# Cross-attention over ten picked rows: one-hot picks, 64-column tiles and an earlier order of loads in the opening

## The chip, the core and the metric

The kernel runs on one core of a Trainium2 chip. The metric is the device time of one execution in microseconds (us); lower is better.

## The reference

For each of 8 batch rows, ten of the 224 rows of `base_hidden` are picked by a score and replaced by cross-attention over 750 context rows, with 16 heads of 32.

```
scores = einsum('bnd,d->bn', base_hidden, score_w[0]) + score_b[0]
_, topk_idx = top_k(scores, 10)
sparse_hidden = take_along_axis(base_hidden, topk_idx[:, :, None], axis=1)
q = sparse_hidden @ Wq.T + bq;  k = scaffold_hidden @ Wk.T + bk;  v = scaffold_hidden @ Wv.T + bv
attn = softmax(q k^T / sqrt(32));  o = attn v
return base_hidden.at[arange(8)[:, None], topk_idx].set(o @ out_w.T + out_b)
```

All data are float32; D is 512.

## The kernel before

Keys and values are never formed. The queries are folded into the key weights (`qk`, a 512-long vector for each of the 160 head and query pairs of a batch row), so logits are context times `qk` (L589), the weighted sum is taken over raw context rows (L608), and the value weights are applied once at the end (`project_values`). A matmul in float32 shows as two passes in the trace, each with a weight load (PEld).

The program is written out by hand for five queues that meet at semaphores. Batch rows 0 and 1 are group 0, rows 2 to 7 group 1. TensorE's order stands at the end of its function, L640 to L671: filler (`keep_warm`, a matmul of ones), `transpose_scores(0)`, filler, `move_idx(0)`, filler, `transpose_picked(0)`, `project_queries(0)`, `fold_keys` (L538), `dot_key_bias(0)` (L569), `logits(0)`, `logits(1)`, `weigh(0)`, `weigh(1)`, then `fold_pairs` (L557) and `dot_key_bias(1)` for group 1, and from there `weigh` and `logits` in turn. Group 1's score transposes, index move, transposes and query projection (L523) are put between the matmuls of `logits(1)`, `weigh(0)` and `weigh(1)`.

VectorE scores each x tile (`score`, L295: two products of 512 columns with a sum), picks eight and then two maxima (`choose_eight`, `choose_rest`, L306 to L322), turns them into row numbers (L330), adds the query bias and spreads the heads on a block diagonal (`spread_queries`, L340), and for each batch row finds the maximum of the logits (L370), a shift for each column (`find_shift`, L377 to L395), subtracts it (L403) and sums the exponentials (L409). ScalarE copies out of PSUM (L234, L241, L251, L264) and takes the exponential (L260). GpSimd writes constants and issues two gathers (one for group 0's 20 rows, a later one for all 80) and the closing scatter of the 80 results.

SyncE's queue (L169 to L194) issues nearly all loads in a fixed order: x tiles 0 and 1, wq, wk, x2 and x3; it then waits for the first gather, and issues context columns 0 and 1, x4 to x7, and context rows 0 and 1, each in a part of 120 lines and one of 5. Later columns are asked for when the logits that used the buffer are done, rows after the weighted sum, each followed by a copy of an x tile to the output; wv and wo come last. ScalarE's queue loads the score weights (broadcast to 112 lines), the score bias and the biases.

## Time and profile before

| | us |
|---|---|
| median of 3 runs (163.14 to 166.14) | 163.26 |
| profiled execution, whole | 162.57 |
| its span, first to last instruction | 160.4 |
| PE busy | 150.5 |
| VectorE (DVE) busy | 83.6 |
| ScalarE (ACT) busy | 22.8 |

The profile is of one execution. PE busy time contains waiting inside the pipeline, and the granted clock says at what speed it ran. A chain "A <- B" is followed back from the last instruction to what released it.

### The profile page before, as it was taken

The page shows a single profiled execution, that of the slowest core. Times are in us where ns is not written, and L with a number is a line of the kernel's source. Part 1 is how long each engine was busy: PE and PEld are TensorE (multiplying, and loading weights), DVE is VectorE, ACT ScalarE, POOL GpSimd, SP SyncE. Part 2 cuts the span into 40 slices and gives each one's busy share as a digit, 9 for nine tenths or more (in the row PEclk, how much of TensorE's full clock was granted, in tenths as well). Part 3 has the DMA queues.
Part 4 walks back from the last instruction along what each step waited for, and adds up shares of the span by engine and source line. Part 5 has one row for each costly group of instructions (what it writes and reads, how often), then busy time and mean ns, then how long its engine had stood idle before and what let it go on. Part 6 is the DMA issues. An engine that isn't in the chain of part 4 may idle for free.

```text
span 160.4 us, 2819 instructions
## 1 busy us (share of the span) xinstructions
PE 150.5 (94%) x1204; PEld 146.1 (91%) x1204; DVE 83.6 (52%) x215; ACT 22.8 (14%) x47; POOL 4.2 (3%) x13
## 2 busy tenths in 40 slices
PE   3879999899989999999999999999999989999990
PEld 3879999899989999999999999999999989998950
DVE  3382030298898905440788808706724740872440
ACT  3000013000021410510021301400500310141100
POOL 3002000000002000000000000000000000000002
PEclk9999965569999999999999999999999999999999
DMA  5998699999999999300699999999999999993001
GB/s 122 297 414 221 218 422 299 254 244 225 214 222 314 357 242 212 120 4 0 189 326 209 310 308 205 215 358 204 237 267 261 219 294 274 354 404 153 6 0 41
DMA packets 5487, 37.05 MB, mean 231 GB/s; under 512 B 850, under 2 KB 850, under 8 KB 2940
## 3 DMA queue, kind: packets, MB, share of 16 engines
q1 hardware_dynamic: 4936, 36.11, 78.2%
q10 hardware_dynamic: 380, 0.40, 1.3%
q0 software_dynamic: 160, 0.37, 0.7%
q8 instruction: 9, 0.15, 0.4%
q14 instruction: 2, 0.02, 0.0%
HBM read 33.04 MB, written 3.83 MB: 230 GB/s over the span
## 4 chain that ended last, share of the span: by engine, by line
PE 74%; DMA 17%; DVE 6%; issue 1%; POOLq 1%; SPq 0%; ACT 0%; DVEq 0%
PE logits_ps L589 26%; PE mix_ps L608 24%; DMA ctx_c<-ctx_cols_dram 12%; PE logits_ps L483 5%; DMA x_sb<-x_dram 4%; PE misc_ps L569 2%; PE logits_ps L635 2%; PE misc_ps L523 2%; PE logits_ps L523 2%; PE mix_ps L538 2%; PE misc_ps L538 2%; PE logits_ps L557 1%; PE mix_ps L557 1%; DVE product L295 1%; PE misc_ps L623 1%
## 5 line engine op out<-in xcount | busy, mean ns | idle before, releaser
L589 PE MATMUL logits_ps<-qk,ctx_c 128*125 128x160 f32 x384 | 55.5, 306 | 0.5 <-DMA ctx_c<-ctx_cols_dram 0.5
L589 PEld LDWEIGHTS logits_ps<-qk,ctx_c 128*125 128x125 f32 x384 | 54.6, 194 | 0.8 <-DMA ctx_c<-ctx_cols_dram 0.8
L608 PE MATMUL mix_ps<-probs,ctx_r 125*128 125x160 f32 x384 | 54.3, 300 | 0.0
L608 PEld LDWEIGHTS mix_ps<-probs,ctx_r 125*128 125x128 f32 x384 | 52.6, 190 | 0.6 <-issue 0.5
L370 DVE TENSOR_REDUCE col_max<-logits_ps 125x160 f32<-125x960 f32 x8 | 9.2, 1154 | 26.2 <-PE logits_ps L589 26.2
L409 DVE TENSOR_REDUCE prob_sum<-probs 125x160 f32<-125x960 f32 x8 | 14.6, 1830 | 4.0 <-ACT probs L260 4.0
L264 ACT ACTIVATE mix<-mix_ps 128x320 f32<-128x320 f32 x16 | 7.0, 439 | 64.8 <-PE mix_ps L608 64.8
L483 PE MATMUL logits_ps<-ones 128*128 128x128 f32 x90 | 13.3, 315 | 2.5 <-DVE row_base L438 2.5
L483 PEld LDWEIGHTS logits_ps<-ones 128*128 128x128 f32 x90 | 12.6, 226 | 2.5 <-POOL row_base_i L207 2.5
L260 ACT ACTIVATE probs<-probs 125x480 f32<-125x480 f32 x16 | 9.3, 604 | 36.1 <-DVE probs L403 36.1
L295 DVE CUSTOM_DVE_ANT_0 product<-x_sb,score_w_sb 112x512 f32<-112x512 f32 x16 | 10.0, 686 | 3.9 <-DMA score_w_sb<-score_w_dram 3.6
L403 DVE TENSOR_TENSOR probs<-logits_ps,shift 125x480 f32<-125x480 f32 x16 | 9.8, 652 | 0.3
L360 DVE COPY key_dot<-misc_ps 125x160 f32<-125x160 f32 (+1 forms) x4 | 1.8, 487 | 9.7 <-PE misc_ps L569 9.7
L340 DVE TENSOR_TENSOR q_diag<-misc_ps,bias_sb 32x40 f32<-32x40 f32 x8 | 1.6, 195 | 7.6 <-PE misc_ps L523 7.6
L340 DVE TENSOR_TENSOR q_diag<-logits_ps,bias_sb 32x120 f32<-32x120 f32 x8 | 2.2, 279 | 5.2 <-PE logits_ps L523 5.1
L390 DVE COPY all_max<-all_max 32x5 f32<-32x5 f32 x24 | 3.9, 162 | 0.8
L569 PE MATMUL misc_ps<-q_diag,key_rep 128*125 128x80 f32 (+1 forms) x16 | 3.8, 401 | 0.5 <-ACT qk L251 0.5
L384 DVE COPY quad_max<-quad_max 32x5 f32<-32x5 f32 x24 | 3.8, 160 | 0.8
L569 PEld LDWEIGHTS misc_ps<-q_diag,key_rep 128*125 128x125 f32 x16 | 3.2, 256 | 0.9 <-issue 0.7
L538 PE MATMUL mix_ps<-q_diag,wk_sb 128*128 128x80 f32 x16 | 3.9, 425 | 0.0
L538 PE MATMUL misc_ps<-q_diag,wk_sb 128*128 128x80 f32 x16 | 3.8, 421 | 0.0
L414 DVE RECIPROCAL inv_sum<-misc_ps 128x320 f32<-128x320 f32 x1 | 2.2, 2158 | 3.2 <-PE misc_ps L576 3.2
(79 smaller groups left out, 84.8 us busy)
## 6 DMA issues: line engine op xcount, KB each, us to landing
ctx_c<-ctx_cols_dram SPq DMA_DIRECT2D x8, 1500.0 KB, 14.6
ctx_r<-ctx_rows_dram SPq DMA_DIRECT2D x8, 1440.0 KB
x_sb<-x_dram SPq DMA_DIRECT2D x8, 448.0 KB, 13.0
out_dram<-x_sb SPq DMA_DIRECT2D x8, 448.0 KB, 14.3
wq_sb<-wq_dram SPq DMA_DIRECT2D x1, 1024.0 KB, 8.5
wk_sb<-wk_dram SPq DMA_DIRECT2D x1, 1024.0 KB, 10.9
wv_sb<-wv_dram SPq DMA_DIRECT2D x1, 1024.0 KB, 15.7
wo_sb<-wo_dram SPq DMA_DIRECT2D x1, 1024.0 KB, 17.4
```

The lines of the kernel that those rows point to most:

```text
L260: nc.scalar.activation(part, part, ACT.Exp, scale=SCALE).then_inc(exp_done, 1)
L264: nc.scalar.activation(mix[:, 2 * half:2 * half + 2, :, b * TOPK:(b + 1) * TOPK], mix_ps[half][:, 0:2 * HQ].rearrange("p (t h q) -> p t h ...
L295: nc.vector.tensor_tensor_reduce(out=products[j][:, :], in0=x_sb[:, b, j, :], in1=score_w_sb[:, :], scale=1.0, scalar=0.0, op0=ALU.mult, o ...
L370: nc.vector.tensor_reduce(col_max[0:S_P, :], tiles(n).rearrange("p k t c -> p c k t"), AX.XY, ALU.max)\
L403: nc.vector.tensor_tensor(probs[n][:, k * BANK_T:(k + 1) * BANK_T, :], tiles(n)[:, k, :, :], shift[:, :].unsqueeze(1).broadcast_to([S_P, B ...
L409: nc.vector.tensor_reduce(prob_sum[:, b, :], probs[n][:, :, :].rearrange("p t c -> p c t"), AX.X, ALU.add)\
L483: nc.tensor.matmul(logits_ps[1][:, 1, 0:P], ones[:, :], ones[:, :], start=True, stop=True)
L523: last = nc.tensor.matmul(q_to[:, k * nq:(k + 1) * nq], wq_sb[:, t, e * P:(e + 1) * P], picked_T[g][:, t, b0 * TOPK:b1 * TOPK], start=(t = ...
L538: last = nc.tensor.matmul(fold_ps[u % 4][:, k * w:(k + 1) * w], wk_sb[:, e, step * P:(step + 1) * P], q_diag[0][:, e, :, :, :].rearrange(" ...
L569: last = nc.tensor.matmul(key_ps[g][e // 2][0:S_P, (e % 2) * w:(e % 2 + 1) * w], key_rep[:, e, :], q_diag[g][:, e, :, :, :].rearrange("p b ...
L589: last = nc.tensor.matmul(logits_ps[n][0:S_P, t // BANK_T, (t % BANK_T) * HQ:(t % BANK_T + 1) * HQ], ctx_c[n][:, f, t, :], qk[:, b, f, :], ...
L608: last = nc.tensor.matmul(mix_ps[half][:, f * HQ:(f + 1) * HQ], ctx_r[n][:, t, c:c + P], probs[n][:, t, :], start=(t == 0), stop=(t == S_T ...
```

## The change

Group 0's rows are no longer gathered. The picked row numbers are spread over 112 lines by a matmul with ones, compared with each line's own row number (`one_hot`), and the rows are picked out of the x tiles in SBUF by matmuls of 32 columns by 112 lines, in two halves, copied by ScalarE and VectorE, and joined and transposed by matmuls with a constant `regroup`. One gather of 80 rows is left; `choose_eight(1)` and `choose_rest(1)` go ahead of `find_max(0)`, and its index move into `logits(1)`.

The weights of `join_rows`, `project_queries` and `fold_keys` are cut into tiles of 64 columns that write two halves of the lines; `fold_keys` runs both head halves of a step into one bank, so that ScalarE copies each of its four steps once. `dot_key_bias` makes 32 lines in place of 125, and the biased maximum is built on 32 lines by 5 instead of 125 by 160. The heads are spread with two instructions a half (bias, then `head_mask`) instead of four, which also makes the memsets of `q_diag` needless. The score weights come as one line and are spread by a matmul; the score bias is added ahead of the transposes. `logits_by_step` runs over the four key steps outermost, so that it can begin when the first is copied.

On SyncE the wait for the gather goes, x tiles stand between wq, wk and the context columns, wv, wo and five of the eight x copies go ahead of context columns 4, and context rows come in one load of 128 lines, three of them zero.

```diff
-WARM_SCORES, WARM_CHOICE, WARM_GATHER = 11, 14, 18
-CTX_MAIN = 120
+WARM_SCORES, WARM_CHOICE, WARM_N = 9, 7, 128
+FIRST = GROUPS[0][1]
+PART = 32
+TILE = 64
+EARLY_COPIES = 5
...
-                sp.dma_start(ctx_r[n][0:CTX_MAIN, :, :], ctx_rows[b, 0:CTX_MAIN, :, :]).then_inc(ctx_r_in[n], 16)
-                sp.dma_start(ctx_r[n][CTX_MAIN:S_P, :, :], ctx_rows[b, CTX_MAIN:S_P, :, :]).then_inc(ctx_r_in[n], 16)
+                sp.dma_start(ctx_r[n][:, :, :], ctx_rows[b, :, :, :]).then_inc(ctx_r_in[n], 16)
...
             load_x(*GROUPS[0])
             sp.dma_start(wq_sb[:, :, :], wq).then_inc(wq_in, 16)
+            load_x(2, 3)
             sp.dma_start(wk_sb[:, :, :], wk).then_inc(wk_in, 16)
-            load_x(GROUPS[1][0], GROUPS[1][0] + 2)
-            sp.wait_ge(gathered[0], 16)
+            load_x(3, 4)
             load_cols(0, 0)
+            load_x(4, B)
             load_cols(1, 1)
-            load_x(GROUPS[1][0] + 2, B)
             load_rows(0, 0)
             load_rows(1, 1)
             for b in range(B):
                 sp.wait_ge(x_in[b], 16)
             sp.wait_ge(logits_done, 1)
             load_cols(2, 0)
-            for b in range(2, B):
-                if b + 1 < B:
-                    sp.wait_ge(logits_done, b)
-                    load_cols(b + 1, (b + 1) % 2)
-                sp.wait_ge(mix_ready[1], b - 1)
-                load_rows(b, b % 2)
-                copy_x(b - 2)
-            copy_x(B - 2)
-            copy_x(B - 1)
+            sp.wait_ge(logits_done, 2)
+            load_cols(3, 1)
+            sp.wait_ge(mix_ready[1], 1)
+            load_rows(2, 0)
+            sp.wait_ge(mix_ready[1], 2)
+            load_rows(3, 1)
             sp.dma_start(wv_sb[:, :, :], wv).then_inc(wv_in, 16)
             sp.dma_start(wo_sb[:, :, :], wo).then_inc(wo_in, 16)
+            for b in range(EARLY_COPIES):
+                copy_x(b)
+            sp.wait_ge(logits_done, 3)
+            load_cols(4, 0)
+            for b in range(5, B):
+                sp.wait_ge(logits_done, b - 1)
+                load_cols(b, b % 2)
+                sp.wait_ge(mix_ready[1], b - 2)
+                load_rows(b - 1, (b - 1) % 2)
+                copy_x(EARLY_COPIES + b - 5)
+            sp.wait_ge(mix_ready[1], B - 2)
+            load_rows(B - 1, (B - 1) % 2)
...
-            act.dma_start(score_w_sb[:, :], score_w.broadcast_to([X_P, D])).then_inc(score_w_in, 16)
-            act.dma_start(score_b_sb[:, :], score_b.broadcast_to([GB, 1])).then_inc(score_b_in, 16)
+            act.dma_start(score_row[:, :], score_w).then_inc(score_w_in, 16)
+            act.dma_start(score_b_sb[:, :], score_b.broadcast_to([X_P, 1])).then_inc(score_b_in, 16)
             act.dma_start(bias_sb[:, :, :], in_bias).then_inc(bias_in, 16)
+
+            def copy_score_w():
+                act.wait_ge(score_w_ps_done, 1)
+                nc.scalar.activation(score_w_sb[:, :], score_w_ps[0:X_P, :], ACT.Copy).then_inc(score_w_done, 1)
+
+            def copy_parts():
+                act.wait_ge(parts_ps_done, 1)
+                nc.scalar.activation(parts[:, 0:D // 2], parts_ps[0], ACT.Copy).then_inc(parts_done, 1)
...
+            copy_score_w()
+            copy_parts()
             copy_queries(0)
-            copy_fold(0)
+            copy_fold()
...
             def choose_eight(g):
...
+                dve.wait_ge(scored, 2 * b1)
+                nc.vector.tensor_scalar(biased_scores[:, :, b0:b1], scores[:, :, b0:b1], score_b_sb[:, 0:1], None, ALU.add)\
+                    .then_inc(topk_step, 1)
                 dve.wait_ge(scores_T, g + 1)
-                link(nc.vector.tensor_scalar(
...
+            def mark_rows():
+                dve.wait_ge(idx_spread, 1)
+                nc.vector.tensor_tensor(
+                    one_hot[:, :, :, 0:TOPK],
+                    idx_ps.rearrange("p (b q) -> p b q", b=FIRST).unsqueeze(2).broadcast_to([X_P, FIRST, 2, TOPK]),
+                    row_name[:, :, :].unsqueeze(3).broadcast_to([X_P, FIRST, 2, TOPK]), ALU.is_equal).then_inc(hot_done, 1)
+
+            def copy_parts():
+                dve.wait_ge(parts_ps_done, 2)
+                nc.vector.tensor_copy(parts[:, D // 2:D], parts_ps[1]).then_inc(parts_done, 1)
+
+            def move_idx():
+                dve.wait_ge(idx_moved, 1)
+                nc.vector.tensor_copy(row_idx[:, :], row_idx_ps).then_inc(idx_ready, 1)
 
             def spread_queries(g):
                 b0, b1 = GROUPS[g]
                 nb = b1 - b0
                 for half in range(2):
...
+                    es = slice(2 * half, 2 * half + 2)
                     dve.wait_ge(q_ps, 2 * g + half + 1)
...
+                    nc.vector.tensor_tensor(
+                        q_sb[g][:, es, :, :], query_ps[g][half][:, 0:2 * nb * TOPK].rearrange("p (t b q) -> p t b q", t=2, b=nb),
+                        bias_sb[:, 0, es].unsqueeze(2).unsqueeze(3).broadcast_to([P, 2, nb, TOPK]), ALU.add).then_inc(q_biased, 1)
+                    dve.wait_ge(q_biased, 2 * g + half + 1)
+                    nc.vector.tensor_tensor(
+                        q_diag[g][:, es, :, :, :].rearrange("p t b h q -> p (t b) h q"),
+                        q_sb[g][:, es, :, :].rearrange("p t b q -> p (t b) q").unsqueeze(2).broadcast_to([P, 2 * nb, HPT, TOPK]),
+                        head_mask[:, :].unsqueeze(1).unsqueeze(3).broadcast_to([P, 2 * nb, HPT, TOPK]), ALU.mult)\
+                        .then_inc(q_done, 1)
...
             def find_shift(b):
...
+                dve.wait_ge(key_dot_done, 1 if b < GROUPS[0][1] else 2)
                 dve.wait_ge(max_step, at + 6)
+                nc.vector.tensor_tensor(biased_max[:, :], all_max[:, :], key_dot[:, b, :], ALU.add).then_inc(max_step, 1)
+                dve.wait_ge(max_step, at + 7)
+                nc.vector.tensor_tensor(head_shift[0:QUAD, :], key_dot[:, b, :], biased_max[:, :], ALU.subtract)\
+                dve.wait_ge(max_step, at + 8)
+                    nc.vector.tensor_copy(head_shift[q * QUAD:(q + 1) * QUAD, :], head_shift[0:QUAD, :]).then_inc(shift_spread, 1)
+                dve.wait_ge(shift_spread, 3 * b + 3)
+                nc.vector.transpose(shift[:, :].rearrange("p (k c) -> p k c", c=QUAD),
+                                    head_shift[:, :].unsqueeze(2).broadcast_to([P, CB, QUAD])).then_inc(shift_done, 1)
...
+            dve.wait_ge(score_w_done, 1)
+            dve.wait_ge(score_b_in, 16)
             score(0)
             score(1)
...
             choose_eight(0)
             choose_rest(0)
...
+            mark_rows()
+            copy_parts()
+            score(2)
+            score(3)
             dve.wait_ge(bias_in, 16)
...
+            nc.vector.tensor_copy(key_rep[:, :, :], bias_sb[:, 1, :].unsqueeze(2).broadcast_to([P, DT, QUAD]))\
                 .then_inc(key_rep_done, 1)
+            dve.wait_ge(mask_done, 1 + HPT)
             spread_queries(0)
+            score(4)
             copy_key_dot(0)
...
+            for b in range(5, B):
                 score(b)
+            choose_eight(1)
+            choose_rest(1)
             find_max(0, 0)
+            move_idx()
             find_shift(0)
             subtract_max(0, 0)
...
             find_max(1, 1)
...
             find_shift(1)
...
+            def spread_score_w():
+                pe.wait_ge(score_w_in, 16)
+                nc.tensor.matmul(score_w_ps[0:X_P, :], ones[0:1, 0:X_P], score_row[:, :], start=True, stop=True)\
+                    .then_inc(score_w_ps_done, 1)
...
+            def spread_idx():
+                pe.wait_ge(idx_diag_done, 1)
+                nc.tensor.matmul(idx_ps, ones[0:FIRST, 0:X_P], idx_diag[0:FIRST, 0, 0:FIRST * TOPK], start=True, stop=True)\
+                    .then_inc(idx_spread, 1)
+
+            def pick_rows():
+                pe.wait_ge(hot_done, 1)
+                for half in range(2):
+                    for b in range(FIRST):
+                        for j in range(2):
+                            at = (2 * b + j) * PART
+                            last = nc.tensor.matmul(parts_ps[half][at:at + PART, :], one_hot[:, b, j, :],
+                                                    x_sb[:, b, j, half * (D // 2):(half + 1) * (D // 2)],
+                                                    start=True, stop=True)
+                    last.then_inc(parts_ps_done, 1)
+
+            def join_rows():
+                pe.wait_ge(regroup_done, 2 * FIRST + 1)
+                pe.wait_ge(parts_done, 2)
+                for t in range(DT):
+                    for j in range(P // TILE):
+                        last = nc.tensor.matmul(picked_ps[0][j * TILE:(j + 1) * TILE, t * FIRST * TOPK:(t + 1) * FIRST * TOPK],
+                                                parts[:, t * P + j * TILE:t * P + (j + 1) * TILE],
+                                                regroup[:, :, :].rearrange("p b q -> p (b q)"), start=True, stop=True)
+                last.then_inc(picked_T_ps, 1)
...
             def project_queries(g):
                 b0, b1 = GROUPS[g]
                 nq = (b1 - b0) * TOPK
                 if g:
...
+                    pe.wait_ge(idx_ready, 1)
                 pe.wait_ge(picked_T_done, g + 1)
                 for half in range(2):
...
                     for k in range(2):
                         e = 2 * half + k
                         for t in range(DT):
...
+                            for j in range(P // TILE):
+                                c = e * P + j * TILE
+                                last = nc.tensor.matmul(query_ps[g][half][j * TILE:(j + 1) * TILE, k * nq:(k + 1) * nq],
+                                                        wq_sb[:, t, c:c + TILE], picked_T[g][:, t, b0 * TOPK:b1 * TOPK],
+                                                        start=(t == 0), stop=(t == DT - 1), skip_group_check=True)
                     last.then_inc(q_ps, 1)
...
+            def logits_by_step(b, n, copied, between):
+                pe.wait_ge(ctx_c_in[n], (b // 2) * 16 + 16)
+                for f in range(DT):
+                    for done in copied:
+                        pe.wait_ge(done, f + 1)
+                    for t in range(S_T):
+                        if f * S_T + t in between:
+                            between[f * S_T + t]()
+                        last = nc.tensor.matmul(
+                            logits_ps[n][0:S_P, t // BANK_T, (t % BANK_T) * HQ:(t % BANK_T + 1) * HQ],
+                            ctx_c[n][:, f, t, :], qk[:, b, f, :], start=(f == 0 and t % BANK_T == 0), stop=(f == DT - 1),
+                            skip_group_check=True)
...
-            pe.wait_ge(consts_done, 4)
-            pe.wait_ge(vec_consts, 3)
+            pe.wait_ge(vec_consts, 1)
+            spread_score_w()
             keep_warm(WARM_SCORES)
+            pe.wait_ge(consts_done, 6)
             transpose_scores(0)
             keep_warm(WARM_CHOICE)
-            move_idx(0)
-            keep_warm(WARM_GATHER)
-            transpose_picked(0)
-            keep_warm(2)
+            spread_idx()
+            pick_rows()
+            keep_warm(1)
+            join_rows()
             pe.wait_ge(wq_in, 16)
             project_queries(0)
             pe.wait_ge(wk_in, 16)
             fold_keys()
             dot_key_bias(0)
-            pe.wait_ge(qk_done, QK_UNITS)
-            logits(0, 0, {})
-            logits(1, 1, {2: lambda: transpose_scores(1)})
-            weigh(0, 0, {4: lambda: move_idx(1)})
-            weigh(1, 1, {12: lambda: transpose_picked(1), 18: lambda: project_queries(1)})
+            logits_by_step(0, 0, [qk_done], {20: lambda: transpose_scores(1)})
+            pe.wait_ge(key_rows_done, DT)
+            logits(1, 1, {8: move_idx})
+            weigh(0, 0, {})
+            weigh(1, 1, {12: transpose_picked, 18: lambda: project_queries(1)})
             fold_pairs()
             dot_key_bias(1)
-            pe.wait_ge(low_copied, QK_STEPS)
-            pe.wait_ge(high_copied, QK_STEPS)
-            logits(2, 0, {})
+            logits_by_step(2, 0, [low_copied, high_copied], {})
             logits(3, 1, {})
...
-        "ctx_rows": ctx.reshape(B, S_P, S_T, D),
+        "ctx_rows": np.concatenate([ctx.reshape(B, S_P, S_T, D), np.zeros((B, P - S_P, S_T, D), ctx.dtype)], axis=1),
```

## Rows read from the trace of the kernel before

**Rows 1.** The page: busy time by engine, and two lines of its 40 slices.
```profile
PE 150.5 (94%) x1204; PEld 146.1 (91%) x1204; DVE 83.6 (52%) x215; ACT 22.8 (14%) x47; POOL 4.2 (3%) x13
...
PEclk9999965569999999999999999999999999999999
DMA  5998699999999999300699999999999999993001
```

**Rows 2.** The chain in order of time: start us, us, what.
```profile
12.79 4.21 PE logits_ps L483 x36
...
18.00 3.65 PE misc_ps L523 x32
...
30.99 8.53 PE logits_ps L589 x48
...
59.15 3.52 PE logits_ps L523 x32
...
68.34 1.82 PE misc_ps L569 x8
70.16 13.04 PE logits_ps L589 x96
...
109.31 20.03 DMA ctx_c<-ctx_cols_dram
```

**Rows 3.** Timeline: start us, us, engine line op out<-in xcount [idle before <-releaser].
```profile
2.47 4.77 PEld L483 LDWEIGHTS logits_ps<-ones 128*128 128x128 f32 x22 [2.47 <-POOL row_base_i L207]
...
6.15 0.69 DVE L295 CUSTOM_DVE_ANT_0 product<-x_sb,score_w_sb 112x512 f32<-112x512 f32 x1 [3.58 <-DMA score_w_sb<-score_w_dram]
...
7.80 0.69 DVE L295 CUSTOM_DVE_ANT_0 product<-x_sb,score_w_sb 112x512 f32<-112x512 f32 x1 [0.33 <-DMA x_sb<-x_dram]
...
9.63 0.44 DVE L306 TENSOR_SCALAR score_rows<-misc_ps,score_b_sb 2x224 f32<-2x224 f32 x1 [0.52 <-PE misc_ps L489]
...
12.26 0.23 DVE L322 SCALAR_TENSOR_TENSOR idx_diag<-top_idx,row_base,own_batch 2x20 f32<-2x20 uint32 x1
...
17.39 0.24 ACT L234 ACTIVATE picked_T<-misc_ps 128x80 f32<-128x80 f32 x1 [13.91 <-PE misc_ps L508]
...
43.66 1.22 DVE L403 TENSOR_TENSOR probs<-logits_ps,shift 125x480 f32<-125x480 f32 x2
...
45.94 1.14 PEld L608 LDWEIGHTS mix_ps<-probs,ctx_r 125*128 125x128 f32 x8
```

**Rows 4.** Stretches, PE alone: window, its length, PE busy (passes), PEclk, DMA share, GB/s.
```profile
18.00:21.10 3.10, 3.10 (x30) 1.00 0.91 356
21.20:34.70 13.50, 13.02 (x58) 0.50 1.03 307
...
150.10:152.40 2.30, 2.30 (x128) 1.00 0.03 7
```

**Rows 5.** Stretches, all engines; the last three numbers are PEclk, DMA share, GB/s.
```profile
17.40:25.20 7.80, 7.80 (x54) 7.80 (x54) 1.56 (x8) 1.15 (x5) 0.00 (x0) 0.74 0.95 376
12.60:15.60 3.00, 3.00 (x28) 2.98 (x28) 0.47 (x2) 0.00 (x0) 1.11 (x1) 1.00 0.95 249
40.20:47.40 7.20, 7.12 (x53) 6.88 (x51) 6.57 (x23) 1.17 (x2) 0.00 (x0) 1.00 1.00 216
25.20:32.60 7.40, 6.92 (x31) 6.73 (x31) 1.54 (x5) 1.51 (x5) 0.00 (x0) 0.50 1.06 263
```

**Rows 6.** DMA issues: out<-in engine op xcount, KB each, median us to landing.
```profile
score_w_sb<-score_w_dram ACTq DMA_DIRECT2D x1, 224.0 KB, 5.3
...
out_dram<-y_sb,row_idx POOLq DMA_INDIRECT x1, 2.6
```

**Rows 7.** Groups by shape: line engine op xcount | busy us, mean ns | idle before.
```profile
L395 DVE TENSOR_TENSOR shift<-key_dot,max_rows 125x160 f32<-125x160 f32 x8 | 2.6, 325 | 0.3
...
L241 ACT ACTIVATE qk<-logits_ps 128x480 f32<-128x480 f32 x2 | 1.1, 571 | 1.2 <-PE logits_ps L557 1.2
...
L431 DVE TENSOR_TENSOR y_sb<-logits_ps,out_b_sb 80x256 f32<-80x256 f32 x2 | 0.8, 420 | 2.1 <-PE logits_ps L635 2.1
```

More of the change, by code:

```diff
@@ L501, in move_idx, with transpose_picked @@
+            def move_idx():
+                pe.wait_ge(idx_diag_done, 2)
+                for k, (b0, b1) in enumerate(GROUPS):
+                    last = nc.tensor.matmul(row_idx_ps, idx_diag[0:b1 - b0, k, :], ones[0:b1 - b0, 0:1],
+                                            start=(k == 0), stop=(k == 1))
                 last.then_inc(idx_moved, 1)
-            def transpose_picked(g):
-                nq = GROUPS[g][1] * TOPK
-                picked_ps = misc_ps[1] if g == 0 else logits_ps[0][:, 0, :]
-                pe.wait_ge(gathered[g], 16)
+            def transpose_picked():
+                pe.wait_ge(gathered, 16)
+                pe.wait_ge(shifted, 2)
@@ L525, in project_queries @@
                     last.then_inc(q_ps, 1)
             def fold_keys():
[L528 to L541 removed]
+                w = HC * FIRST
@@ new lines, in fold_keys @@
+                for half in range(2):
+                    pe.wait_ge(q_done, half + 1)
+                    for step in range(QK_STEPS):
+                        for e in range(2 * half, 2 * half + 2):
+                            for j in range(P // TILE):
+                                c = step * P + j * TILE
+                                last = nc.tensor.matmul(fold_ps[step][j * TILE:(j + 1) * TILE, e * w:(e + 1) * w],
+                                                        wk_sb[:, e, c:c + TILE],
+                                                        q_diag[0][:, e, :, :, :].rearrange("p b h q -> p (b h q)"),
+                                                        start=True, stop=True)
+                        if half:
+                            last.then_inc(qk_ps, 1)
```

224 lines of the change are left out of this document (96 added, 128 removed).

## The prediction

> **What bounds the kernel now.** I read the page first: TensorE (PE) is busy 94% of the span, but its granted clock reads 6, 5, 5, 6 tenths in four slices around 20 to 36 us, so part of that busy time is slow work [rows 1]. The chain in order of time [rows 2] says which PE work matters. From 70.16 us on it is a string of blocks of 6.52 us, one of L589 (logits) and one of L608 (weighted sum) for each batch row, with one gap: a context tile that was asked for at 109.31 and landed at 129.34, when PE had just run dry. The change leaves the arithmetic of these blocks alone. What it can win lies ahead of 70.16: an opening of 31 us in which no logit is made, then 39 us to the end of the first two rows. The timeline of the opening [rows 3] shows its links: score weights (6.15), second x tile (7.80), choice of rows (9.63 to 12.49), a gather during which PE runs filler to 17.0, and then four PE stages of narrow matmuls.
>
> Two views price these stages. By the clock view [rows 4] PE is busy 3.10 of 3.10 us from 18.0 on at a clock of 1.00 (2.4 GHz), and at 0.50 (1.2 GHz) from 21.2 to 34.7: it fell while PE never rested (128-column weight loads for 20 moving columns) and rose 3.8 us after the 160-column logits began. By the DMA view [rows 5] x loads (112 lines of 4 KB) move at 249 to 263 GB/s, context columns (128 lines) at 376, and context rows (120 lines and 5) at 216 with the engines 100% busy.
>
> **The change, in the order of time** (us of the profiled span; "was" is the old time).
>
> *Scores.* Before, the 224 KB broadcast landed 5.3 us after its issue at 0.75 and the first score began at 6.15 [rows 3, 6]. Now one line of 2 KB lands. No row shows such a load; from below the closing scatter landed in 2.6 us, from above the broadcast in 5.3 [rows 6]. I take 2.6, as one line is the lightest of these: 3.4. PE spreads it in two passes of 512 columns at half clock; a warm pass of 128 took 217 ns there (4.77 us over 22 [rows 3]), so 2 x 0.85 = 1.7, and ScalarE copies 512 columns in 0.6 (480 took 571 ns [rows 7]): 5.8. The second x tile loses 0.23 MB of competition, 0.8 us: 7.0. Two scores of 1.25 end at 8.4 (was 9.11). With 5.3 for the line it is 11.0, 1.9 later than before.
>
> *Choice.* The bias add on 2 x 224 (0.44) becomes one on 4 columns (0.1) ahead of the transposes; the rest, 2.42 from there to 12.49 [rows 3], now reads PSUM, 2.75: 8.4 + 0.2 + 0.35 + 2.75 = 11.7 (was 12.49).
>
> *Picks in place of the gather.* Was: 12.49 to 17.63, when the transposed rows were copied [rows 3]. Now: spread 0.3; one_hot 0.3; 16 passes of 256 columns in 32-column tiles. The trace has such tiles: 128 passes of 80 columns in 2.30 us [rows 4], 18 ns each where 80 columns at the rate of L589 (136 ns for 160 [rows 2]) would need 68. So four run at once, and 16 passes take 1.1 with hops. VectorE copies the second half in 0.42 (256 columns [rows 7]); the join is 16 passes of 64-column tiles, 0.5 to 0.9; the copy 0.24. Sum with hops 3.3: 15.0.
>
> *Projection and fold with 64-column tiles.* No row has them. Bounds: two overlap fully, 57 / 2 = 28 ns a pass (with 128 columns 3.65 / 32 = 114 ns [rows 2]), or not at all, 57. The nearest rows, the 32-column tiles, overlap fully, so I take 28: 64 passes 1.9 us (was 3.65), from 15.05 to 16.95. Now VectorE's order matters: score(2) and score(3) stand ahead of spread_queries(0), and score(3) waits for an x tile that SP asks for behind wq, x2 and wk. At 376 for 128 lines and at 262 for x: x1 7.0, wq 9.8, x2 11.55, wk 14.35, x3 16.1. Score(3) ends at 17.35 and the spread starts at 17.5, 0.5 after q. It costs 0.6 a half (0.2 for the bias, 0.33 for 160 columns by L395 [rows 7]): 18.1 and 18.7. By then PE has idled and done narrow work, so I take half clock: 64 fold passes of 80 columns, 133 ns each and two at once: 18.2 to 22.5 (20.4 at full clock). Key bias, 8 passes in 32-column tiles: 0.3 (its like at 68.34 took 1.82). **Logits(0) start at 22.8 (was 30.99).**
>
> *Then the loads bound it.* Behind x3 come c0, x4 to x7 and c1, 1.75 us for each x, 4.1 for each context tile (1.54 MB at 376): c0 20.2, x4 21.95, x7 27.2, c1 31.3. Logits(0) reach their 21st group at 28.2; x7's score, bias add and transposes are done at 29.0, so logits(0) end near 30 and logits(1), which need c1, run from 31.3 to 38.2. VectorE: choice(1) 29.0 to 31.6, maximum to 32.8; then move_idx waits for PE's ninth group of logits(1) and ends at 33.95, with find_shift(0) queued behind it; the shift takes 2.4, and from there to the first weighted sum it was 2.28 (43.66 to 45.94 [rows 3]). **Weigh(0) at 38.6 (was 45.94).** With logits(0) at either clock this moves by under 0.5, as c1 sets it.
>
> *Second weighted sum.* 38.6 + 6.52 = 45.15; + 6.52 + 0.3 transposes + 1.9 projection (was 3.52 [rows 2]) = 53.9; pair folds 4.0 as before; key bias 0.4 (was 1.82): **logits(2) at 58.3, was 70.16: 11.85 saved.** The one gather left runs from 34 and is used at 48; the old first one had PE wait 4.21 [rows 2]. VectorE's second spread, 1.0 us, lies beside the last quarter of the sum, 1.63.
>
> *Steady state and end.* Context rows come in one load of 128 lines, 2.4% more bytes. At 376 a batch row needs 4.1 + 4.2 + 1.8 = 10.1 us of DMA in 13.04, so the late tile, 0.55 us of PE, goes. Next late is c4, now queued behind r3, wv, wo and five copies: 53.9 + 4.2 + 5.6 + 9.2 (2.29 MB at 249) + 4.1 = 77.0, wanted at 58.3 + 19.6 = 77.9. Each shift gets two adds of 5 columns in place of two of 160 (325 ns): 0.3 us a row of VectorE beside PE work, worth nothing. The removed memsets lay under VectorE's wait of 3.58 [rows 3]. From 150.1 on nothing changes.
>
> **Sum.** 11.85 + 0.55 = 12.4 off a span of 160.4: 148.0. The profiled execution took 162.57, 2.17 outside the span: 150.2. The median of the runs, 163.26, is 0.4% above it: **150.8 us**.
>
> A rule that speaks against one term: by the rows above context rows move at 216 GB/s in 120 lines and columns at 376 in 128 [rows 5]. The Trainium skill ("DMA: Bandwidth & Descriptors", section "Why a DMA increments its semaphore by 16 and not by 1") says that a transfer runs on the largest number of engines up to 16 that divides its lines: 15 for 120, 16 for 128. By that count alone the new load gains one part in 15, and the sum would be 152.5 (first rival). No run here shows yet which it is.
>
> **Rivals.**
> *Rows no faster.* The row loads keep their pace but for one more engine in 15: 230 GB/s, 6.8 us each. For it: the engines read 100% busy at 216. Against: 376 for the columns. r1 lands at 44.9, wanted at 45.15; c4 at 53.9 + 6.8 + 5.6 + 9.2 + 4.1 = 79.6, 1.7 late: 152.5.
> *64-column tiles don't overlap.* For it: no row has them. Against: 32-column tiles do. Projection to 18.7, fold 64 x 133 ns, logits(0) at 27.5, weigh(0) at 41.8, and 1.8 more for the second projection: 5.0 later, 155.8.
> *The stream of inputs hides the gain.* The opening is then one queue of loads: all of the 7.9 MB between x1 and c1 move at 263 GB/s, the rate of x [rows 5], and take 30.0: c1 at 37.0, 5.7 later, 156.5. For it: DMA reads 9 in most slices [rows 1]. Against: 376 for the columns, on the same queue and in the same opening.
> *Slower: the clock stays low.* Fillers shrink from 45 matmuls to 17, and the new opening breaks PE's work at the choice, the one-hot, the copies and the spread. If the 0.50 of 21.2 to 34.7 lasts through logits(0), logits(1) and weigh(0), each costs 13.0 instead of 6.5 (3.8 us at half clock cost the old logits(0) 2.0: 8.53 [rows 2]): weigh(0) ends at 62.5 instead of 45.15, 168 us. It passes the old time if the clock is still at half near 52 us. For it: it fell while PE was busy throughout. Against: it rose 3.8 us into the logits and never fell again [rows 1, 4].
> *Loads faster than priced:* c1 3 us sooner, 147.8.
>
> **Numbers.** Forecast 0.60, rows no faster 0.10, tiles 0.09, stream 0.09, clock 0.05, faster loads 0.07. The range goes from 146, below the faster loads, to 157, past tiles and stream, and leaves out the clock and the tails. A measurement of this kernel tells about 2% from no change: below 160.0 is faster, 0.90; within, the tails of tiles and stream, 0.05; slower the clock, 0.05.
>
> **What would show it.** Right: picked_T copied by 15, VectorE waiting for x at score(3), 64-column passes near 28 ns, L589 beginning near 22.8, PE waiting for c1 near 30, rows at over 350 GB/s, no wait for c4 or c7. Wrong: passes at 57 ns, a clock of 0.5 well past 30 us, score weights after 7 us, PE idle near 77 us.

## The result, and the profile after

| | before | after |
|---|---|---|
| median of 10 runs each, us | 163.4 (161.94 to 166.46) | 157.3 (154.46 to 160.06) |
| ratio, 95% interval | | 0.9554 (0.9492 to 0.9617) |
| profiled execution, us | 162.57 | 156.98 |
| its span, us | 160.4 | 155.2 |
| logits(0), weigh(0), logits(2) begin | 30.99, 45.94, 70.16 | 24.17, 45.44, 65.54 |

Faster by 4.5%, as forecast in sign, where 7.6% was forecast. The median is 157.3 against 150.8, 0.3 us above the upper end of the range; the ratio, applied to the 163.26 that the forecast began from, gives 156.0, inside it. The ratios are of the fast executions of each kernel and the medians of all of them; the changed kernel's ran from 153.5 to 160.1 us, and the profiled one, 156.98, stands near their middle but is not among the fast. The last row of the table says where to look. Logits(0) gained 6.8 us, 0.8 of which was left at weigh(0) (45.94 is the start of its first weight load; read so, after has 45.14, and 45.44 is where the chain puts it): the loss lies between them. What the span kept, 5.2 us, came mostly behind weigh(0): from there to logits(2) it was 24.2 us and is 20.1 to 20.4.

The page of after, lines as in [rows 1]:

```profile
PE 141.0 (91%) x1274; PEld 133.5 (86%) x1274; DVE 81.1 (52%) x213; ACT 22.9 (15%) x45; POOL 4.8 (3%) x24
...
PEclk9999569996599999999999999999999999999999
DMA  5799999999949371999999898499595064000001
```

PE's share of busy time fell, and PEclk now has two dips, at 16 to 23 and 35 to 43 us, where before it had one. The chain of after in order of time, as [rows 2]:

```profile
7.10 27.63 DMA ctx_c<-ctx_cols_dram
...
34.87 3.45 PE logits_ps L692 x16
38.31 0.62 PE misc_ps L589 x4
38.94 6.50 PE logits_ps L692 x32
45.44 9.78 PE mix_ps L709 x72
...
57.17 2.01 PE logits_ps L613 x64
...
65.54 6.71 PE logits_ps L678 x48
72.25 6.52 PE logits_ps L692 x48
```

The opening of the chain no longer runs over VectorE and PE. Behind the issues on SyncE it is one transfer, c1, issued at 7.10 and landed at 34.73, with logits(1) behind it at 34.87: the opening has become a matter of loads. The timeline shows what waited (in brackets the idle time ahead and who ended it), as [rows 3]:

```profile
2.21 2.01 PE L549 MATMUL mix_ps<-score_row,ones 1*112 1x512 f32 x2 [2.21 <-DMA score_row<-score_w_dram]
...
7.71 0.69 DVE L335 CUSTOM_DVE_ANT_0 product<-x_sb,score_w_sb 112x512 f32<-112x512 f32 x1 [5.34 <-DMA score_b_sb<-score_b_dram]
...
16.95 0.24 ACT L275 ACTIVATE picked_T<-misc_ps 128x80 f32<-128x80 f32 x1 [1.71 <-PE misc_ps L581]
...
17.34 3.61 PE L613 MATMUL logits_ps<-picked_T,wq_sb 128*64 128x20 f32 x64 [0.42 <-ACT picked_T L275]
18.16 0.69 DVE L335 CUSTOM_DVE_ANT_0 product<-x_sb,score_w_sb 112x512 f32<-112x512 f32 x1 [1.22 <-DMA x_sb<-x_dram]
...
24.61 0.69 DVE L335 CUSTOM_DVE_ANT_0 product<-x_sb,score_w_sb 112x512 f32<-112x512 f32 x1 [3.07 <-DMA x_sb<-x_dram]
...
34.87 3.45 PE L692 MATMUL logits_ps<-qk,ctx_c 128*125 128x160 f32 x16 [2.04 <-DMA ctx_c<-ctx_cols_dram]
```

And windows of after, as [rows 5] (the last three numbers: PEclk, DMA share, GB/s):

```profile
17.34:20.95 3.61, 3.61 (x68) 3.61 (x70) 1.89 (x7) 0.00 (x0) 0.00 (x0) 0.50 0.99 364
...
20.00:29.00 9.00, 9.00 (x125) 8.79 (x124) 4.87 (x17) 1.43 (x4) 0.00 (x0) 0.87 1.03 272
29.80:36.00 6.20, 2.66 (x19) 2.37 (x19) 4.85 (x17) 0.00 (x0) 0.00 (x0) 1.00 1.01 386
...
35.00:43.00 8.00, 8.00 (x36) 7.65 (x37) 3.74 (x15) 0.66 (x2) 1.10 (x1) 0.57 1.00 418
...
36.10:42.90 6.80, 6.80 (x28) 6.45 (x27) 3.46 (x14) 0.56 (x1) 1.10 (x1) 0.50 1.01 423
```

Four things are to be seen. The stretch of context rows, with columns c2 behind them (the last two windows), moves 418 to 423 GB/s where rows moved at 216; from 35.0 to 39.7, which by the bytes is rows alone, it moves 428. The x tiles (20 to 29) still move at 272. PE is idle for over half of 29.80 to 36.00, and right after that its clock is at the lower level, 1.2 GHz, for 6.8 us. So logits(1) came 3.6 us later than forecast and then took 10.57 us to weigh(0). From 72.25 on there is no wait for a DMA, as forecast.

### The profile page after: what moved, and what is told of

Its sections match the earlier page's. It is cut to its first block, busy times and chain, and to the rows that moved or that the text cites. A ratio compares the mean times of both kernels' runs of the same rounds, so it can differ in the third digit from the quotient of the medians.

```text
span 155.2 us, 2968 instructions
## 1 busy us (share of the span) xinstructions
PE 141.0 (91%) x1274; PEld 133.5 (86%) x1274; DVE 81.1 (52%) x213; ACT 22.9 (15%) x45; POOL 4.8 (3%) x24
## 4 chain that ended last, share of the span: by engine, by line
PE 75%; DMA 18%; SPq 4%; issue 1%; POOLq 1%; DVE 0%
PE mix_ps L709 34%; PE logits_ps L692 27%; DMA ctx_c<-ctx_cols_dram 18%; PE logits_ps L678 4%; SPq L181 3%; PE logits_ps L736 2%; PE logits_ps L647 1%; PE logits_ps L613 1%; PE mix_ps L647 1%; PE misc_ps L724 1%; POOLq L58 1%; PE logits_ps L724 1%; PE misc_ps L665 0%; SPq L174 0%; PE misc_ps L589 0%
## 5 line engine op out<-in xcount | busy, mean ns | idle before, releaser
L692 PE MATMUL logits_ps<-qk,ctx_c 128*125 128x160 f32 x288 | 43.4, 313 | 2.0 <-DMA ctx_c<-ctx_cols_dram 2.0
L692 PEld LDWEIGHTS logits_ps<-qk,ctx_c 128*125 128x125 f32 x288 | 42.3, 199 | 2.3 <-issue 2.3
L678 PE MATMUL logits_ps<-qk,ctx_c 128*125 128x160 f32 x96 | 13.7, 301 | 0.0
L678 PEld LDWEIGHTS logits_ps<-qk,ctx_c 128*125 128x125 f32 x96 | 13.1, 188 | 0.5 <-issue 0.4
L544 PEld LDWEIGHTS logits_ps<-ones 128*128 128x128 f32 x34 | 5.9, 265 | 2.0 <-issue 1.9
L544 PE MATMUL logits_ps<-ones 128*128 128x128 f32 x34 | 6.4, 360 | 0.0
L613 PE MATMUL logits_ps<-picked_T,wq_sb 128*64 128x20 f32 (+1 forms) x128 | 5.7, 249 | 0.4 <-ACT picked_T L275 0.4
L613 PEld LDWEIGHTS logits_ps<-picked_T,wq_sb 128*64 128x64 f32 x128 | 5.5, 182 | 0.7 <-issue 0.7
L254 POOL DMA_INDIRECT out_dram<-y_sb,row_idx x1 | 0.9, 922 | 111.6 <-DVE y_sb L488 111.6
L450 DVE COPY head_shift<-head_shift 32x5 f32<-32x5 f32 x24 | 3.9, 163 | 0.8
L556 PE MATMUL misc_ps<-ident,biased_scores 112*2 112x112 f32 (+1 forms) x4 | 0.7, 258 | 3.8 <-DVE biased_scores L348 3.8
L549 PE MATMUL mix_ps<-score_row,ones 1*112 1x512 f32 x2 | 2.0, 1106 | 2.2 <-DMA score_row<-score_w_dram 2.2
```

The costliest lines, as they stand in the source:

```text
L544: nc.tensor.matmul(logits_ps[1][:, 1, 0:WARM_N], ones[:, :], ones[:, 0:1].broadcast_to([P, WARM_N]), start=True, stop=True)
L613: last = nc.tensor.matmul(query_ps[g][half][j * TILE:(j + 1) * TILE, k * nq:(k + 1) * nq], wq_sb[:, t, c:c + TILE], picked_T[g][:, t, b0 * ...
L678: last = nc.tensor.matmul(logits_ps[n][0:S_P, t // BANK_T, (t % BANK_T) * HQ:(t % BANK_T + 1) * HQ], ctx_c[n][:, f, t, :], qk[:, b, f, :], ...
L692: last = nc.tensor.matmul(logits_ps[n][0:S_P, t // BANK_T, (t % BANK_T) * HQ:(t % BANK_T + 1) * HQ], ctx_c[n][:, f, t, :], qk[:, b, f, :], ...
```

## The experiments

Each run is given beside the kernel before on the same chip: the ratio of the two, with its interval; the changed kernel's own is 0.9554 (0.9492 to 0.9617). Run against run, the ratios are compared.

**Rows in 120 lines again.**

```diff
-                sp.dma_start(ctx_r[n][:, :, :], ctx_rows[b, :, :, :]).then_inc(ctx_r_in[n], 16)
+                sp.dma_start(ctx_r[n][0:120, :, :], ctx_rows[b, 0:120, :, :]).then_inc(ctx_r_in[n], 16)
+                sp.dma_start(ctx_r[n][120:S_P, :, :], ctx_rows[b, 120:S_P, :, :]).then_inc(ctx_r_in[n], 16)
...
```

> The 125 row lines again in 120 and 5, everything else as changed. My theory (the shape of 120 lines is what made the rows slow): the stretch from 35 to 43 us goes back from 400 to 454 GB/s to the neighbourhood of 216, r0 and r1 land 3 to 5 us later, weigh(1) or logits(2) begins by a wait for a DMA again, and the time rises by 0.5 to 3 us, to 158 to 160. Rival (the rows came faster because nothing else stood in the queue beside them): the stretch stays above 350 GB/s and the time stays at 157.3 within 0.7.

Measured: 164.16 us (163.24 to 167.16), ratio 1.0095 (1.0033 to 1.0157). All of the gain is gone. The stretch in which the rows load, as a window of this kernel, then its DMA view:

```profile
34.00:43.00 9.00, 4.52 (x16) 4.23 (x16) 2.03 (x5) 0.00 (x0) 0.00 (x0) 0.51 1.01 216
```

```profile
DMA packets 186, 1.94 MB, mean 216 GB/s; under 512 B 26, under 2 KB 26, under 8 KB 28
```

The DMA view of the changed kernel from 35 to 43 us, whose window stands above:

```profile
DMA packets 326, 3.34 MB, mean 418 GB/s; under 512 B 41, under 2 KB 41, under 8 KB 56
```

The 16 engines are full in both (share 1.01 and 1.00), and the packets are alike, 10.4 and 10.2 KB. But one takes 16 x 9.0 x 1.01 / 186 = 0.78 us of an engine here and 16 x 8.0 / 326 = 0.39 there. A busy share of 1.0 was no sign that the bytes could not come faster. The chain of this kernel says where the time went:

```profile
6.89 31.45 DMA ctx_c<-ctx_cols_dram
...
38.48 4.60 PE logits_ps L693 x16
...
50.27 9.78 PE mix_ps L710 x72
...
77.12 14.71 DMA ctx_c<-ctx_cols_dram
```

Of the 6.8 us between the two profiles 4.8 are there at weigh(0), 50.27 against 45.44: c1, which is asked for ahead of the rows, landed at 38.34 in place of 34.73, and logits(1) took 11.79 us to weigh(0). Most of the rest is logits(4), which waited for c4 until 91.87, so here the loads reach into the steady state too. How much of c1's delay the rows made is not shown: with rows in 128 lines its landing differed by 2.6 us between profiles (below). My expectation was too small (158 to 160).

**The old kernel with 128-line rows alone, and with 128-line rows and x.** The same load line in the kernel before; for the second, x padded with zero rows to 256 rows a batch.

> The kernel before with one part of the change alone: context rows in one load of 128 lines. My theory (with the old opening the loads are not the bound; only the late tile, 0.55 us of PE, waits for rows): the time falls by 0.3 to 1.0 us, the old weigh(0) stays near 46 us. Rival (the rows were worth 7 us in the changed kernel because they are worth that anywhere): the time falls by 4 us or more.

> The kernel before with both loads in 128 lines, context rows and x, and its old opening with the gather. My theory (the shapes of the loads pay only where the loads are the bound, which the new opening made them): the second x tile lands sooner and the first choice ends 0.5 to 1 us sooner, so the time falls by 1 to 2 us. Rival (most of what the change and the 128 lines of x bring is loading, not the opening): it falls by 5 us or more.

Measured: 162.25 (161.69 to 163.59), ratio 0.9949 (0.9910 to 0.9988), and 162.36 (161.91 to 163.54), ratio 0.9998 (0.9950 to 1.0047). The first is my theory's 0.8 us. The second misses the expected 1 to 2 us: x was there, but the first score waited until 6.88 for the broadcast weights, so the choice ended no sooner than before. Neither shape is worth more than a microsecond with the old opening, and rows in 128 lines are worth 5.4%, some 9 us, with the new one (0.9554 against 1.0095). The gain belongs to the pair.

**x in 128 lines, in the changed kernel.**

```diff
-    x_pairs = x.rearrange("b (p j) d -> p b j d", j=2)
+    x_pairs = x_pad.rearrange("b (p j) d -> p b j d", j=2)
...
-        x_sb = sb("x_sb", [X_P, B, 2, D])
+        x_sb = sb("x_sb", [P, B, 2, D])
...
```

> The x tiles are padded with rows of zeros to 256 rows a batch and so land in 128 lines of 4 KB instead of 112 (14% more bytes of x); the gather still reads the unpadded x. In the changed kernel the stretch of x4 to x7 moved 254 to 294 GB/s, and c1, the last transfer that logits(1) waits for, landed at 34.87 us. Theory A (112 lines load the transfer's engines unevenly, as 120 did with the rows): the x stretch rises to 350 GB/s or more, c1 lands at 32 us or sooner, logits(1) begins there, and the time falls by 1 to 3 us, to 154.5 to 156.5. Theory B (the lines are no limit here, bytes are): c1 lands 1 to 2 us later, near 36, and the time stays within 1 us of 157.3 or rises by 1.

Measured: 152.8 us (150.37 to 153.43), ratio 0.9328 (0.9232 to 0.9424), an interval clear of the changed kernel's. More bytes, and 2.3% less time, some 4 us. Window and timeline:

```profile
20.00:29.00 9.00, 9.00 (x130) 8.79 (x129) 4.75 (x16) 1.64 (x4) 0.00 (x0) 0.69 1.03 426
```

```profile
33.22 2.34 PE L692 MATMUL logits_ps<-qk,ctx_c 128*125 128x160 f32 x16
```

The window moves 426 GB/s in place of 272 at the same DMA share (x4 to x7 load sooner here, and 17 to 23 us, where they stand by the bytes, moves 411), and logits(1) follow logits(0) with no wait: c1 landed at 29.0. So 112 lines are slow too.

**Three runs on c1's landing.** c1 was asked for in two halves by key step, with logits(1) in that order; the rows were held back until c1 had landed; the wait for the bias of the scores was moved behind the first two scores.

```diff
-            load_cols(1, 1)
+            sp.dma_start(ctx_c[1][:, 0:2, :, :], ctx_cols[1, :, 0:2, :, :]).then_inc(c1_half, 16)
+            sp.dma_start(ctx_c[1][:, 2:4, :, :], ctx_cols[1, :, 2:4, :, :]).then_inc(ctx_c_in[1], 16)
...
```

> c1 is asked for in two halves by key step, and logits(1) runs its steps in that order, so that its first half can begin with the first half of c1. Theory A (c1's landing sets logits(1), and the idle time before it is what lets the clock fall): the first half lands at 32 to 33 us instead of 34.87, logits(1) begins there, the clock stays up or falls for less time, weigh(0) begins at 41 to 44 instead of 45.44, and the time falls by 1 to 4 us. Theory B (the last lines of a transfer come late whatever is asked for, and the clock falls in any case): the first half lands at 32 to 33, PE waits again for the second in the middle, the clock is at half for most of logits(1), weigh(0) begins at 45 to 46, and the time is 157 within 1.

```diff
+            sp.wait_ge(ctx_c_in[1], 16)
             load_rows(0, 0)
```

> SyncE asks for context rows 0 and 1 only when c1 has landed. In after, 10.2 MB had moved when c1 landed though only 8.9 MB stood ahead of it and with it in the queue. Theory A (the rows behind c1 share the engines' or the memory's rate with it): c1 lands 2 to 3 us sooner, near 32, logits(1) begin there. Theory B (each DMA engine works off its own list in order, and c1 ends with the engine that lags): c1 lands at 34.9 as before within 0.5 us, and rows 0 land about 3 us later, still ahead of weigh(0).

```diff
-            dve.wait_ge(score_b_in, 16)
             score(0)
             score(1)
+            dve.wait_ge(score_b_in, 16)
```

> The wait for the score bias stands behind the first two scores instead of ahead of them. Scores then begin with the weights and x0, near 5.5 us instead of 7.71, end near 8.9 instead of 10.3, and the picks, the projection and logits(0) come about 1 us sooner. Theory A (c1 sets weigh(0)): logits(1) still begin when c1 lands, 34.9, and the time is within 0.5 us of after. Theory B (the opening's chain of scores and picks sets it): about 1.3 us shorter.

Measured: halves 155.15 us (153.09 to 156.66), ratio 0.9479 (0.9396 to 0.9562), which overlaps the changed kernel's: in its profile weigh(0) begins at 43.91, 1.5 sooner, but the time alone doesn't settle it. PE did not wait for c1 there but for the scores of x4 to x7:

```profile
33.52 0.35 PE L558 MATMUL misc_ps<-ident,biased_scores 112*6 112x112 f32 x2 [2.79 <-DVE biased_scores L350]
33.71 5.11 PE L685 MATMUL logits_ps<-qk,ctx_c 128*125 128x160 f32 x24
```

The 24 passes from 33.71 are the last 8 of logits(0) and the first 16 of logits(1). Rows late 157.73 (157.22 to 158.35), ratio 0.9656 (0.9574 to 0.9738): c1 landed at 37.4, no sooner for being alone and later than both theories said. Logits(0) began at 27.5 there, so that opening was behind before the edit could act. Bias late 157.84 (156.45 to 159.14), no ratio: the first score began at 5.37 in place of 7.71, and logits(1) still waited for c1 until 35.51. So the bias cost nothing there; c1 covered it. In four profiles whose queue is the same up to c1 (the changed kernel, bias late, wv and wo late, rows late) it landed at 34.73, 35.37, 36.64 and 37.37. The windows of the second run show how a transfer ends when nothing stands behind it:

```profile
30.00:33.00 3.00, 3.00 (x24) 2.99 (x22) 2.95 (x10) 0.00 (x0) 0.00 (x0) 1.00 1.00 318
33.00:34.00 1.00, 0.23 (x2) 0.00 (x0) 0.67 (x3) 0.00 (x0) 0.00 (x0) 1.00 0.75 254
34.00:35.00 1.00, 0.03 (x1) 0.03 (x2) 0.88 (x5) 0.00 (x0) 0.00 (x0) 1.00 0.27 99
35.00:36.00 1.00, 1.00 (x9) 0.99 (x10) 0.60 (x3) 0.00 (x0) 0.00 (x0) 1.00 0.10 38
36.00:37.40 1.40, 0.42 (x4) 0.18 (x2) 1.33 (x6) 0.00 (x0) 0.00 (x0) 0.85 0.04 17
```

The share falls from 1.00 over four microseconds, as it would if the engines finish one by one and c1 has landed only when the last has. What moved behind 33.0, at the 318 GB/s before it, would have been done at 34.3; the uneven end cost some 3 us. In the changed kernel the ones that finish early go on with the rows, which is the next thing to read: by 35.00 its SyncE queue (q1; packets, MB, share) had moved 9.98 MB, though only 8.84 MB stood in it up to c1 (eight x tiles of 448 KB, wq and wk of 1024, c0 and c1 of 1500). With the rows held back q1 had moved just these 8.84 MB when c1 landed.

```profile
q1 hardware_dynamic: 1693, 9.98, 91.7%
```

**Clock: fillers where PE idles.**

```diff
-            logits_by_step(0, 0, [qk_done], {20: lambda: transpose_scores(1)})
+            def fill_and_transpose():
+                keep_warm(6)
+                transpose_scores(1)
+
+            logits_by_step(0, 0, [qk_done], {20: fill_and_transpose})
+            keep_warm(9)
```

> Adds filler matmuls where PE idles in the profile of after: 6 ahead of transpose_scores(1) (PE idle 29.85 to 31.4 us) and 9 between logits(0) and logits(1) (idle 32.9 to 34.87). Theory A (the pause before c1 lets the granted clock fall, at 36.1, and logits(1) run at half clock): logits(1) take 6.9 us in place of 10.3, the clock row stays at 1.0 from 23 us on, the span is about 3 us shorter, 152. Theory B (the clock falls because of the narrow work of the whole opening, whatever stands in the pause): logits(1) still take about 10 us, span unchanged within 0.5.

Measured: 155.43 us (155.04 to 156.39), ratio 0.9534 (0.9450 to 0.9618), so by its time not apart from the changed kernel. Its window and timeline:

```profile
36.00:43.00 7.00, 7.00 (x55) 6.81 (x54) 4.25 (x15) 0.70 (x2) 1.10 (x1) 1.00 1.01 427
```

```profile
36.18 2.33 PE L692 MATMUL logits_ps<-qk,ctx_c 128*125 128x160 f32 x16
...
43.61 0.65 PE L709 MATMUL mix_ps<-probs,ctx_r 125*128 125x160 f32 x3 [0.18 <-ACT probs L298]
```

The clock stays at 1.00, and logits(1) to weigh(0) take 7.43 us in place of 10.57. So the second dip cost 3.1 in the profile of the changed kernel. Of these 1.3 were lost again: the last filler ended just ahead of logits(1), which began that much later than in the changed kernel.

Other profiles bear on this. Two had no wait ahead of logits(1), x in 128 lines and 128-column tiles, and took 7.4 and 7.3 us to weigh(0) with the clock at 1.00. Three had the wait without fillers: bias late took 9.2, rows late 8.9, wv and wo late 9.2, so there the dip cost 1.5 to 1.8. In the last two the clock had stood at 1.00 through the whole opening, and fell all the same behind the wait. This is the one with wv and wo late:

```profile
36.77 4.08 PE L692 MATMUL logits_ps<-qk,ctx_c 128*125 128x160 f32 x16 [2.29 <-DMA ctx_c<-ctx_cols_dram]
...
45.95 0.78 PE L709 MATMUL mix_ps<-probs,ctx_r 125*128 125x160 f32 x4 [0.18 <-ACT probs L298]
```

```profile
PEclk9999999997899999999999999999999999999999
```

**128-column tiles again** (`TILE = 128`).

> join_rows, project_queries and fold_keys with 128-column weights in place of two tiles of 64, all else as in after. If 64-column tiles overlap: first projection 3.65 us at full clock or 7 at half (3.6 in after, at half), fold about 7 us at half clock (3.2 in after), second projection 3.65 instead of 2.0. Theory A (c1 hides the first group's part): only the second projection's 1.6 us and what passes c1 (logits(0) starting 5 us later end near 38 instead of 32.9, 2 to 3 us) are lost: 3 to 5 us longer. Theory B (tiles gain nothing): time as after within 0.5 us.

Measured: 161.04 us (159.57 to 161.58), ratio 0.9877 (0.9794 to 0.9959), clear of the changed kernel's. Its chain:

```profile
17.08 6.99 PE logits_ps L613 x32
24.07 1.81 PE mix_ps L626 x8
...
56.73 1.67 PE mix_ps L709 x12
58.41 3.52 PE logits_ps L613 x32
```

32 passes of 128 columns take 6.99 us at half clock where 64 of 64 took 3.61, and 3.52 at full clock where they took 2.01, 31 ns each. Two tiles do run at once, and it shows in the time: 3.2% between the two ratios.

**Late wv, wo and copies.** Their issues moved back to the end of SP's list.

> Undoes the early loads of wv and wo and the early copies of five x tiles: they stand at the end of the queue as before the change. Theory A (these were moved only for their place and bring nothing, as c4 was not waited for either way): the time stays at 157.3 within 0.7, with wv landing ahead of its first use. Rival (they took the shared queue's time from the stream of the last batches): the time rises by over 1 us, with a wait for a DMA in the last blocks or before the output projection.

Measured: 158.24 us (156.29 to 159.14), ratio 0.9673 (0.9592 to 0.9755). The intervals overlap, and the profile has no wait for a DMA after logits(1); weigh(0) began at 45.95, which is ahead of anything that this edit moves. Nothing shows that these early issues bring or cost anything.

**Both late loads taken away, then the clock too.** x in 128 lines and the bias wait moved, without and with three more fillers (`WARM_SCORES, WARM_CHOICE = 10, 9`).

> The changed kernel with x in 128 lines (which took the wait for c1 away) and the wait for the bias of the scores moved behind the first two scores. With the late loads alone removed, the chain began with that bias, which landed at 7.4 us. Theory A (now the opening is the path, so that wait counts): scores begin at 5.4 instead of 7.67, the choice ends 1 to 2 us sooner, weigh(0) begins at 38.6 to 39.7 instead of 40.65, the time is 151 to 152. Theory B (another load or VectorE's scores of x4 to x7 is late next, as in the run that moved this wait alone): weigh(0) stays within 0.5 of 40.65 and the time at 152.8 within 0.7.

> The same with one more filler matmul ahead of the scores' transposes and two more beside the choice. Theory A (the idle stretches of PE in the opening are what lets the clock fall): the clock stays at 1.00 through picks, projection and fold, which then take 2.0 and 2.2 us instead of 3.6 and 4.3, weigh(0) begins near 36 to 37.5, the time is 148.5 to 150. Theory B (it falls in the narrow matmuls themselves, with PE busy, as it did in the kernel before): projection and fold still take 3 to 4 us each, weigh(0) within 0.7 us of the run without the added fillers.

Measured: 149.58 us (149.22 to 150.52), ratio 0.9167 (0.9077 to 0.9257), and 148.91 (147.95 to 151.10), ratio 0.9077 (0.8964 to 0.9190). The edit of the bias, worth nothing while c1 was late, counts now: weigh(0) begins at 40.65 with x in 128 lines alone and at 37.45 in the first run, sooner than either theory said. Of these 3.2 us 1.7 are there when the choice ends (11.73 against 13.41). The rest goes with the clock, which stood at 0.50 from 12.0 to 25.6 us in the one profile and from 14.5 to 21.3 in the other; nothing shows that the edit did that. The two kernels' intervals overlap narrowly. Timeline and PEclk of the second:

```profile
15.22 2.05 PE L613 MATMUL logits_ps<-picked_T,wq_sb 128*64 128x20 f32 x64 [0.42 <-ACT picked_T L275]
17.21 0.77 PE L626 MATMUL mix_ps<-q_diag,wk_sb 128*64 128x80 f32 x16
...
29.55 2.41 PE L692 MATMUL logits_ps<-qk,ctx_c 128*125 128x160 f32 x16 [0.48 <-DMA ctx_c<-ctx_cols_dram]
...
37.05 0.65 PE L709 MATMUL mix_ps<-probs,ctx_r 125*128 125x160 f32 x3 [0.18 <-ACT probs L298]
```

```profile
PEclk9999999999999999999999999999999999999999
```

The clock is at 1.00 throughout this profile, and the projection took 2.05 us in place of 3.61. Yet weigh(0) came only 0.4 sooner than without the fillers, as logits(1) wait for c1 again: with the opening short enough, the loads are the bound once more. Both of these kernels are clear of the changed one, and the second is 9.2% under the kernel before. The two can't be told apart by their intervals. Nor did fillers alone decide the clock: the run with late wv and wo had the changed kernel's opening and stood at 1.00 from 15 to 35 us in its profile.

## Why the forecast was right in sign and too large in size

The span was forecast at 148.0 and measured at 155.2, 7.2 apart. By its own steps: logits(1) began behind c1 at 34.87 (31.3 forecast), 3.57; from logits(1) to weigh(0) 10.57 us (7.3), 3.27; from weigh(0) to logits(2) 20.1 (19.7), 0.4; from there on 89.7, as forecast.

*The step that failed is "Then the loads bound it": c1 at 31.3.* The bound was named rightly, and the mean rate too: SyncE's queue moved 9.98 MB by 35.00, 285 GB/s, and 8.84 MB at that rate would be 31.0 us. What I left out is that a transfer, as the windows with the rows held back read, has landed when its slowest engine is done. 9.98 - 8.84 = 1.1 MB of rows had gone ahead of it by then, which is 2.9 us at the 386 GB/s of that stretch and 3.9 at the mean; 3.57 were missed. I had put c1's bytes behind x's, one after the other, as one queue with one speed. The run with rows held back bears this out by its end, which cost some 3 us, though c1 came no sooner there. The one with x in 128 lines shows what lifts it: not less unevenness (1.3 MB of rows had gone ahead of c1 at 29.0) but more speed. Why the engines end unevenly is open.

*The second failure stands in one clause:* "With logits(0) at either clock this moves by under 0.5". That weighed the clock before the wait for c1 and not after it. PE idled from 32.9 to 34.87 as forecast ("PE waiting for c1 near 30"), and the clock was at half from 36.1 to 42.9. The filler run puts that at 3.1 us in this profile, and the other profiles with the wait at 1.5 to 1.8. It does not come in every execution: two of the changed kernel's twelve had a mean clock of 1.000 and took 154.46 and 154.72 us. My rival of the clock had the right mechanism but the old dip prolonged, 168 us; what came was a second dip, behind a new wait. The rival nearest in time was the stream of inputs, 156.5, but with c1 at 37.0 by a slow c1. In this profile only x was that slow (272 GB/s); the rest was c1's uneven end and the clock. With wv and wo late, and with rows late, c1 landed at 36.6 and 37.4, as late as that rival said.

*Scores.* The line of score weights was there at 2.21 (3.4 forecast) and their copy done at 4.86 (5.8). I had read passes of 217 ns in the old opening as half clock; the granted clock there, from 2.5 to 7.3 us, is 1.00, so what slowed them is open. The two passes of the spread took 2.01 us (1.7). But I gave no price to the 0.4 KB of bias beside it, now spread over 112 lines and waited for ahead of the first score: it landed at 7.5, 6.2 us after its issue. Scores ended at 10.2 (8.4). The cost was hidden behind c1, as the run with the wait moved shows; with x in 128 lines it was 1.7 us by the end of the choice.

*Picks, projection, fold.* From the choice to picked_T copied took 3.7 us (3.3). The 64-column passes took 31 ns at full clock (28 taken, between 28 and 57): the right end. At half clock the first projection cost 3.61 (1.9), and the fold 3.2 (4.3), as the clock rose in it. x3 was late, as named, at 18.16 (16.1). Logits(0) began at 24.17 (22.8).

*Rows in 128 lines.* Priced at 0.55 us, by the late tile alone, and with 376 GB/s for the rate. The rate was 428. Their worth in the new opening was 5.4%, some 9 us: with 120 lines the new opening gave nothing. I had the price of this rival at 1.7 us; it is five times that. By the rule that I had weighed against it, the largest number of engines that divides the lines (the Trainium skill, "DMA: Bandwidth & Descriptors", section "Why a DMA increments its semaphore by 16 and not by 1"), 120 lines lose one engine in 16, and 112 lines none. The trace disagrees on both as a measure of speed: 216 against 418 GB/s, and 272 against 426. The rows agree with the Trainium skill's "Rules for kernel authors" on the same page, which wants 128 lines for the full bandwidth. The Trainium skill, "SBUF — State Buffer", section "Door 1: The DMA port swizzle", lets the bandwidth depend on how many of 16 ports of SBUF the lines reach; by its table 112 and 120 lines reach all 16 as 128 do, so by that count too they would lose nothing. No run here shows a port, and the cause stays open.

*Second weighted sum, steady state.* The gaps went as forecast: projection 2.01 (1.9), key bias 0.54 (0.4), neither c4 nor c7 waited for.

## What to carry to other kernels

When an opening is made shorter, price what then becomes the bound as carefully as what was removed: here the shorter opening was worth nothing by itself and 4.5% with faster loads, and the loads were worth under 1 us by themselves. Take a DMA's landing from the slowest of its engines, not from bytes over a mean rate, and read GB/s beside the busy share: engines that read full moved 1.5 to 2 times as much once each load filled 128 lines, even where an eighth of x's lines was padding. And where a wait for a load is forecast on PE, put the clock that follows it into the sum.

## What the hardware showed that was not expected

- Loads of 4 to 12 KB lines at the same DMA share of 1.0: rows in 120 lines 216 GB/s, in 128 lines 428; x in 112 lines 272, padded to 128 lines 411 to 426.
- A broadcast of 4 bytes to each of 112 lines landed 6.2 us after its issue; a single line of 2 KB, issued just ahead of it on the same queue, was there in under 1.5.
- With c1 alone in the queue, the DMA share went 1.00, 0.75, 0.27, 0.10, 0.04 over some four microseconds before it had landed. Between four profiles with the same queue up to c1 its landing differed by 2.6 us.
- The clock fell twice in the profile of the changed kernel, once among the picks, where PE idled for 0.2 to 0.9 us between short stages, and once 1.2 us after the wait of 2.04 us for c1. Both dips can be gone: the last run stood at 1.00 through the same narrow matmuls, and with wv and wo late the same opening kept 1.00 up to the wait for c1. In the kernel before it had fallen while PE was busy [rows 4]. What sets the one and the other apart was not tried.
